# One load of an adjacency chunk split into pieces of 105, 21 and 2 partitions

**Trace summary.** How to read it: one execution, slowest core, us unless ns; L and a number is a source line. 1 busy time by engine, 2 the same in 40 slices (tenths; PEclk the granted TensorE clock), 3 DMA queues, 4 the chain that set the end, 5 groups by cost and what they waited for, 6 DMA issues and landing times.

```text
span 122.1 us, 956 instructions; the slowest of 8 cores (120.4 to 122.1 us)
## 1 busy us (share of the span) xinstructions
PE 72.3 (59%) x402; PEld 27.4 (22%) x402; DVE 17.7 (14%) x61; ACT 2.4 (2%) x6; POOL 1.4 (1%) x9
## 2 busy tenths in 40 slices
PE   0003963885162798666666648764776464977791
PEld 0001211121011022111111125221222221366690
DVE  0003122133031181000000103400000000053001
ACT  0000000000000000000000000500000000000001
POOL 4000000000000000000000000000000000000000
PEclk9999996579999558999999999999999999999999
DMA  2999999999999999999999999999999999999712
GB/s 48 282 258 305 321 310 354 336 354 345 345 356 337 350 333 357 330 352 330 336 349 333 320 359 335 365 326 329 344 332 323 322 360 335 316 355 324 283 40 85
DMA packets 6628, 38.07 MB, mean 312 GB/s; under 512 B 864, under 2 KB 1248, under 8 KB 3296
## 3 DMA queue, kind: packets, MB, share of 16 engines
q1 hardware_dynamic: 5328, 33.59, 82.4%
q10 hardware_dynamic: 1296, 4.42, 11.0%
HBM read 37.75 MB, written 0.26 MB: 311 GB/s over the span
## 4 chain that ended last, share of the span: by engine, by line
DMA 57%; SPq 34%; PE 5%; issue 1%; ACT 0%; DVE 0%
DMA adj_ring<-adj_chunks 57%; SPq L149 34%; PE acc L201 4%; PE back L237 1%; ACT squares L190 0%; DVE normed L291 0%; ACT std L194 0%; PE back L209 0%; DVE rstd L288 0%
## 5 line engine op out<-in xcount | busy, mean ns | idle before, releaser
L201 PE MATMUL acc<-adj_ring,x_and_u 128*64 128x512 f32 (+2 forms) x376 | 69.0, 506 | 46.4 <-DMA adj_ring<-adj_chunks 35.0
L201 PEld LDWEIGHTS acc<-adj_ring,x_and_u 128*64 128x64 f32 x376 | 24.3, 145 | 89.7 <-DMA adj_ring<-adj_chunks 58.6
L255 DVE SCALAR_TENSOR_TENSOR x_and_u<-x_and_u 128x512 f32<-128x512 f32 x8 | 5.5, 693 | 34.9 <-DMA x_and_u<-xu 34.9
L284 DVE COPY acc_sb<-acc 128x512 f32<-128x512 f32 (+2 forms) x3 | 1.5, 514 | 58.1 <-PE acc L201 58.1
L260 DVE TENSOR_SCALAR x_and_u<-x_and_u 128x512 f32<-128x512 f32 x8 | 3.4, 427 | 0.3
L185 ACT ACT_TABLE_LOAD x1 | 1.3, 1283 | 76.7 <-DVE mean_var L308 76.7
L209 PE MATMUL back<-twofold,acc_sb 128*128 128x64 f32 x14 | 2.0, 282 | 0.7 <-DVE acc_sb L284 0.7
L209 PEld LDWEIGHTS back<-twofold,acc_sb 128*128 128x128 f32 x14 | 1.7, 191 | 2.0 <-DVE acc_sb L284 1.4
L317 DVE TENSOR_SCALAR normed<-summed,mean_var,rstd 128x64 f32<-128x64 f32 x7 | 1.7, 310 | 0.1
L298 DVE TENSOR_TENSOR summed<-back,x_and_u 128x256 f32<-128x256 f32 (+1 forms) x2 | 0.8, 391 | 5.7 <-PE back L209 5.7
L237 PE MATMUL back<-centred,adj_ring 128*128 128x64 f32 x8 | 1.3, 281 | 0.0
(11 more groups left out here) (15 smaller groups left out, 3.2 us busy)
## 6 DMA issues: line engine op xcount, KB each, us to landing
adj_ring<-adj_chunks SPq DMA_DIRECT2D x16, 1024.0 KB, 37.5
adj_ring<-adj_chunks SPq DMA_DIRECT2D x10, 1152.0 KB, 37.1
x_and_u<-xu ACTq DMA_DIRECT2D x8, 512.0 KB, 24.2
adj_ring<-adj_chunks SPq DMA_DIRECT2D x3, 768.0 KB, 34.2
adj_ring<-adj_chunks SPq DMA_DIRECT2D x1, 704.0 KB, 33.3
adj_ring<-adj_chunks SPq DMA_DIRECT2D x1, 576.0 KB, 32.7
adj_ring<-adj_chunks SPq DMA_DIRECT2D x1, 448.0 KB, 30.3
adj_ring<-adj_chunks SPq DMA_DIRECT2D x1, 320.0 KB, 27.8
```

What stands on the lines that cost most here:

```text
L201: return nc.tensor.matmul(acc[g][half * D:(half + 1) * D, 0:cols], drop_tile(t), adj_ring[:, at:at + cols], start=first, stop=last)
L255: nc.vector.scalar_tensor_tensor(out=x_and_u[:, u_cols], in0=x_and_u[:, u_cols], scalar=P_DROP, in1=x_and_u[:, x_cols], op0=ALU.is_ge, op1 ...
L284: nc.vector.tensor_copy(acc_sb[:, 0:blocks * P], acc[g][:, 0:blocks * P]).then_inc(acc_copied, 1)
```

**Starting point.**

- time, median of 3 runs: 124.13 us (123.43 to 124.14)
- profiled execution, its own time: 123.38 us
- its span, slowest core (core 1): 122.1 us; the eight cores 120.4 to 122.1 us
- TensorE matmuls, busy: 72.3 us (59% of the span)
- VectorE, busy: 17.7 us (14%)
- DMA: moved, mean rate: 38.07 MB, 312 GB/s
- granted TensorE clock, core 1: 0.942
- chain that ended last: DMA 57%, SyncE's queue 34%, TensorE 5%

**Reference program.**

```
keep = (u >= 0.1)
x_drop = x * keep / 0.9                    # x, u: 8192 x 64, fp32
y = x + matmul(adj, x_drop)                # adj: 8192 x 8192, fp32, handled as dense
out = (y - mean(y)) / sqrt(var(y) + 1e-5)  # over the 64 columns
```

**Patch.** The first chunk of the last group (12 tiles, 768 KB, 6,144 bytes in each partition) is loaded by three issues instead of one: partitions 0 to 104, 105 to 125, and 126 to 127. Each has a semaphore of its own, and TensorE waits for all three before the first matmul on the chunk. By the change's description the pieces run over 15, 7 and 2 of the 16 DMA engines. All other loads stay as they are.

```diff
--- before.py
+++ after.py
@@ -35,6 +35,11 @@
 LAST = len(GROUPS) - 1
 
 DIRECT_CHUNKS = 2
+
+
+UNEVEN_CHUNKS = [(2, 0)]
+UNEVEN_PARTITIONS = [105, 21, 2]
+assert sum(UNEVEN_PARTITIONS) == P
 DIRECT_TILES = sum(GROUPS[LAST][1][-DIRECT_CHUNKS:])
 FIRST_BLOCK = [sum(blocks for blocks, _ in GROUPS[:g]) for g in range(len(GROUPS))]
 CHUNKS_BEFORE = [sum(len(chunks) for _, chunks in GROUPS[:g]) for g in range(len(GROUPS))]
@@ -101,6 +106,8 @@
 
         xu_loaded = [sem(f"xu_loaded{i}") for i in range(PARTS)]
         adj_loaded = [[sem(f"adj_loaded{g}_{i}") for i in range(len(counts))] for g, (_, counts) in enumerate(GROUPS)]
+        uneven_loaded = [[sem(f"uneven_loaded{n}_{i}") for i in range(len(UNEVEN_PARTITIONS))]
+                         for n in range(len(UNEVEN_CHUNKS))]
         adj_used = sem("adj_used")
         zeros_ready = sem("zeros_ready")
         identity_ready = sem("identity_ready")
@@ -146,6 +153,13 @@
 
                         sp.wait_ge(adj_used, first_group_chunks_under(at + width))
                     block = adj[first:first + width * P].rearrange("(p c) -> p c", p=P)
+                    if (g, i) in UNEVEN_CHUNKS:
+                        n, row = UNEVEN_CHUNKS.index((g, i)), 0
+                        for piece, rows in enumerate(UNEVEN_PARTITIONS):
+                            sp.dma_start(adj_ring[row:row + rows, at:at + width],
+                                         block[row:row + rows, :]).then_inc(uneven_loaded[n][piece], 16)
+                            row += rows
+                        continue
                     sp.dma_start(adj_ring[:, at:at + width], block).then_inc(adj_loaded[g][i], 16)
 
             sp.wait_ge(normed_ready, LAST + 1)
@@ -224,7 +238,11 @@
                     nc.tensor.matmul(back[g][:, 0:D], identity[:], centred[:, 0:D], start=True, stop=False)
                 for i, (before, count, at, _) in enumerate(chunks_of(g)):
 
-                    pe.wait_ge(adj_loaded[g][i], 16)
+                    if (g, i) in UNEVEN_CHUNKS:
+                        for piece in range(len(UNEVEN_PARTITIONS)):
+                            pe.wait_ge(uneven_loaded[UNEVEN_CHUNKS.index((g, i))][piece], 16)
+                    else:
+                        pe.wait_ge(adj_loaded[g][i], 16)
                     for t in range(before, before + count):
                         if g == 0 and t % PART_TILES == 0:
 
```

**Estimate beforehand.** The prediction took the loads to bound the kernel where the change acts. Taking 0.5 us off the tail, with two more issues free, gave 124.1 - 0.5 = 123.6 us, range 122.6 to 124.9 us.

**Effect.** The edit cost 1.8% of the run time.

The changed kernel took 126.31 us (median of 6 runs, 124.81 to 126.97) against 124.13 us before: a ratio of 1.0179, with a 95% interval of 1.0136 to 1.0222. It is slower by 2.2 us; the prediction had 123.6 us, with a range up to 124.9. All ratios here are estimated from the single executions, without those in a slower state of the chip (here the one of 126.97 us), so they differ a little from the quotient of the medians.

The account below looks back on a forecast made before the run.

Parts of the forecast that it names:

- The loads bound the kernel, and the next chunk lands just in time: Last group: TensorE waits 0.73 and 0.84 us for chunks; after 50 matmuls the next lands at 118.08 us, 0.17 us idle.
- The spared engine gains 2.1 us, two lose 0.8, five lose 0.5 and eight gain 0.3, at 23 GB/s per engine: Changed chunk's load: 8 rows leave one engine; two engines get 3 more, five get 2 more, eight get 1 less.
- 0.5 us of the tail goes: End of the loads: if the spared engine is the tail's last, the engines behind it set an end 0.5 us earlier.
- TensorE can follow, since it has idle time there: Last group: TensorE can use earlier landings, having 0.73 + 0.84 us of idle time.
- Two more issues cost nothing: Issuing the changed chunk's loads: no cost from two additional issues, as the queue is far ahead of the landings.
- The strongest way to the other side: Load tail: the last engine has 2 or 3 rows more, landings slip 0.5 to 0.8 us, kernel takes 124.9 us.

**Why the prediction was wrong.**

The main cause: the packets of the chunk's three pieces, and of the loads beside them, were slowed, because of the partitions that each piece covers. In the changed kernel the 6,144-byte packets around this chunk took 433 ns in the median instead of 234, the rate from 103 to 109 us was 226 GB/s instead of 336 on core 0 with the engines busy 100% of the time, and the whole chunk landed at 110.3 us instead of 107.2. The same chunk in loads of 112 and 16 partitions, with 8 rows on every one of the 16 engines, was slower than before by 1.44%; in two loads of 64 by 2.21%; in three loads of all 128 partitions by 0.18%, which is within the noise. A load of partitions 32 to 95, with the loads of 0 to 31 and 96 to 127 behind it, lost 0.44%; of the packets that are about its first 64 rows 28% took 350 ns or more, against 82% where the first load had partitions 0 to 63, and 20% before. With the changed kernel's rows read from other addresses in HBM the median packet still took 442 ns. So it is neither the count of loads nor the even or uneven work, but which partitions a load covers. That engines of one load then write through the same path and slow each other is the reading that fits; no run shows the paths themselves.

The Trainium skill, page "SBUF — State Buffer", section "Door 1: The DMA port swizzle", states that partitions 0 to 63 are reached over only 8 of 16 ports, a block of 32 over 8 as well, and that adding 64 to a partition's number switches to the other port of a pair; it gives each port 27.2 GB/s. An estimate by that page for 8 ports is 8 x 27.2 = 218 GB/s. The trace comes near it: with two loads of 64 partitions, cores 0, 1 and 4 moved 225, 208 and 230 GB/s from 103 to 109 us, a window that also holds packets of the loads beside them. With partitions 32 to 95 first, which by the same section's formula reach all 16 ports, these cores moved 271, 283 and 265 GB/s. The Trainium skill, page "DMA: Bandwidth & Descriptors", section "The descriptor swizzle", has each engine of a 128-partition transfer write one port only; if the pieces of 105 and 112 partitions are dealt out in shares of 7 consecutive partitions, these do not keep to that. No run here shows how they are dealt out or which engine meets which, so how the changed kernel gets to 72% slow packets stays open.

Point by point:

- "The loads bound the kernel, and the next chunk lands just in time": right for the kernel before. After the change it still holds on seven of the eight cores in the profiled execution, where the last group's 120 matmuls end within 0.2 us of the last landing. On the slowest, core 2, TensorE ends them 2.3 us after it.
- "The spared engine gains 2.1 us, two lose 0.8, five lose 0.5 and eight gain 0.3, at 23 GB/s per engine": this is the step that failed. It counted rows and kept the rate. The counts of engines were right, but the rate of all of them fell: a row's packet took 433 ns in the median instead of 234. An engine with 7 rows at 433 ns instead of 8 at 234 ns then needs 7 x 0.433 = 3.0 us instead of 8 x 0.234 = 1.9 us, 1.2 us more where it was to gain 0.3 us. The time of a row stood in the sum as a constant, and the change itself moved it.
- "0.5 us of the tail goes": no run shows this gain. Taken core by core, the last chunk's final landing stood 1.8 us behind the median of its 16 landings before and 2.1 us after (medians of the eight cores; single cores have 1.6 to 3.0 us and 0.5 to 3.4 us). The last landing itself moved back by 1.6 us, in the median of the cores.
- "TensorE can follow, since it has idle time there": a correct reading of an idle time that could only be used if the data came earlier. They came later. The chunk was 3.1 us late, the last chunk of the kernel only 1.6 us, since the loads behind caught up; and the cores' median span grew by the same 1.6 us (121.2 to 122.8 us in the profiled executions).
- "Two more issues cost nothing": right, 1.0018 (0.9988 to 1.0047) with three loads by columns.
- The strongest way to the other side, "the last engine is among those with more rows, 124.9 us", had the direction but not the cause, and too small a size: 0.8 us where 2.2 us were measured. With 8 rows on every engine, in loads of 112 and 16 partitions, the kernel lost nearly as much as the change.

The granted clock added to it, on one core above all. On core 2 TensorE waited 2.07 us for the second group's last chunk, and its clock was 0.50 of full (1.2 GHz) from 108 to 117 us; the last group's matmuls took 9.27 us, 1.56 us more than on core 3 at full clock. Core 2 ended at 125.2 us, the next slowest, core 7, at 123.7, and the slowest core before at 122.1. Cores 4 and 7 had a granted clock of 0.74 and 0.73 from 112 to 117 us, yet ended these matmuls with the last landing. That the wait brought the lower clock is likely but not shown, as the kernel before has such a stretch too (0.66 on core 0 from 99 to 103 us). Cores with the full clock there are late as well: core 0 ended at 122.8 us against 121.1 before. The clock is a second cost behind the first. Over the executions (thirteen before, five after) the middle core lost about 1.2 us (121.65 to 122.85) and the slowest about 2.1 (122.7 to 124.8), so some 0.9 us of the 2.2 is the slowest core falling further behind the others; how much of that is the clock was not measured apart.

**What to carry to other kernels.**

Do not split a load by partitions to balance the DMA engines without measuring what its packets then take. If only smaller pieces are wanted, a load of all 128 partitions may be cut by columns, which cost nothing measurable here; it moves no row from one engine to another. Read DMA share and GB/s together: a share of 1.00 beside a rate that falls by a third means that the packets got slower, not that there is more work. In a cost by rows per engine, the time of one row is a premise that the split itself can break.

**What had not been expected of the hardware.**

After the slow stretch the loads ran faster than in any six microseconds of the kernel before: core 0 moved 383 GB/s from 109 to 115 us, where the kernel before has 336 from 99 to 109 us and 366 at its best, at a DMA share of about 1 in both. Every kernel with slow packets shows it (375 GB/s with 112 and 16 partitions); the one cut by columns does not, with 325:

```profile
109.00:115.00 6.00, 5.13 (x64) 1.00 0.99 325
```

It gave back part of the delay: 3.1 us late at the changed chunk became 1.6 us at the last one. The packets say where the rate comes from, but not why: of the 4,608-byte packets of the last group's fourth chunk, 13% took over 1.4 times their median in the kernel before, and 2% in the changed one. No run isolates what makes the packets slow or fast there.
